# A message product of a graph layer on VectorE, made in two parts, one of them in PSUM

**Profiler page.** How to read it: one execution, slowest core, us unless ns; L and a number is a source line. 1 busy time by engine, 2 the same in 40 slices (tenths; PEclk the granted TensorE clock), 3 DMA queues, 4 the chain that set the end, 5 groups by cost and what they waited for, 6 DMA issues and landing times. The chain is left out here.

```text
span 5062.3 us, 106063 instructions
## 1 busy us (share of the span) xinstructions
PE 4198.0 (83%) x16426; PEld 2347.8 (46%) x16427; DVE 3760.5 (74%) x8164; ACT 3190.2 (63%) x10234; POOL 3444.4 (68%) x3493
## 2 busy tenths in 40 slices
PE   4888898788888888678888888888888888874898
PEld 3666555566666666522222222222222222254566
DVE  7666666788889888667877787888887888747223
ACT  5454433377777777367777777777777777774221
POOL 4777777777777777777777777777777777703500
PEclk9999999999999999889999999999999999995899
DMA  4444444444444444366666676667666766750000
GB/s 134 137 155 157 149 151 148 148 131 134 132 134 134 132 133 133 106 190 195 204 197 197 196 202 197 203 200 202 201 201 196 201 201 201 198 168 1 29 17 26
DMA packets 496922, 781.30 MB, mean 154 GB/s; under 512 B 165704, under 2 KB 269768, under 8 KB 496845
## 3 DMA queue, kind: packets, MB, share of 16 engines
q1 hardware_dynamic: 337100, 339.03, 25.5%
q0 software_dynamic: 159744, 441.38, 25.5%
HBM read 518.04 MB, written 262.02 MB: 154 GB/s over the span
## 5 line engine op out<-in xcount | busy, mean ns | idle before, releaser
L1248 POOL DMA_INDIRECT region_c<-y_d,scratch x1712 | 1742.4, 1018 | 545.2 <-issue 397.7
L1379 PE MATMUL ring<-region_c,scratch 128*128 128x512 f32 x3424 | 1723.1, 626 | 333.7 <-DVE region_c L1315 333.5
L545 POOL DMA_INDIRECT sorted_d<-scratch x1616 | 1590.3, 984 | 551.0 <-issue 499.6
L1047 PE MATMUL ring<-scratch 128*128 128x256 f32 x3232 | 902.6, 404 | 245.8 <-DVE scratch L636 153.0
L1379 PEld LDWEIGHTS ring<-region_c,scratch 128*128 128x128 f32 x3424 | 587.2, 191 | 973.4 <-issue 973.4
L1331 ACT ACTIVATE bank<-region_c,scratch 128x64 f32<-128x64 f32 x3424 | 957.1, 302 | 55.0 <-DMA region_c<-y_d,scratch 54.9
L1340 ACT ACTIVATE acc<-ring x857 | 505.0, 589 | 569.5 <-PE ring L1379 544.0
L1047 PEld LDWEIGHTS ring<-scratch 128*128 128x128 f32 x3232 | 579.1, 194 | 515.6 <-DVE scratch L636 221.8
L1277 DVE TENSOR_TENSOR region_c<-region_c,scratch 128x512 f32<-128x512 f32 x428 | 296.7, 693 | 452.9 <-DMA region_c<-y_d,scratch 452.8
L1331 ACT ACTIVATE scratch<-region_c,scratch 128x64 f32<-128x64 f32 x1712 | 573.6, 335 | 0.0
L1294 DVE TENSOR_TENSOR region_c<-region_c,scratch 128x768 f32<-128x768 f32 x428 | 422.5, 987 | 0.0
(11 more groups left out here) (316 smaller groups left out, 6262.1 us busy)
## 6 DMA issues: line engine op xcount, KB each, us to landing
scratch<-sorted_d SPq DMA_DIRECT2D x856, 262.0 KB, 3.4
region_c<-y_d,scratch POOLq DMA_INDIRECT x1712, 3.2
sorted_d<-scratch POOLq DMA_INDIRECT x1616, 2.6
region_c<-conv_d SPq DMA_DIRECT2D x49, 384.0 KB
conv_d<-acc SPq DMA_DIRECT2D x72, 256.0 KB
scratch<-in_a_dram SPq DMA_DIRECT2D x101, 64.0 KB
y_d<-acc SPq DMA_DIRECT2D x49, 128.0 KB
sc_d<-acc SPq DMA_DIRECT2D x49, 128.0 KB
```

What stands on the lines that cost most here:

```text
L545: pool.indirect_dma_start(e.sorted_d, bass.IndirectOffsetOnAxis(ap=idx[:, slot:slot + 1], axis=0), rows[:, slot], None).then_inc(put[slot] ...
L1047: mm = pe.matmul(bank_w[s][:, k * D:(k + 1) * D], h2T[h][:, q * P:(q + 1) * P], w3z[:, k], start=True, stop=True)
L1248: pool.indirect_dma_start(y[k][:, t], None, e.y_d, bass.IndirectOffsetOnAxis(ap=pay[k][:, t, DST:DST + 1].bitcast(U32), axis=0)).then_inc( ...
L1379: mm = pe.matmul(e.ring[:, bass.ds(now, 512)], hot[k][:, t], msg[k][:, t], start=False, stop=(t % 2 == 1), skip_group_check=True)
```

**Old kernel.**

- median of three runs: 5063.02 us (5052.22 to 5067.36)
- the profiled execution's own time: 5064.16 us, span 5062.3 us
- PE, DVE, ACT, POOL busy: 83%, 74%, 63%, 68% of the span
- granted TensorE clock, mean: 0.961
- DMA, mean over the span: 154 GB/s
- stretch 3000 to 3500 us: PE, DVE, ACT, POOL busy: 432.70, 403.81, 373.36, 382.59 us
- POOL gathers from 2700 us on, ns min / median / max: 941 / 946 / 1745

**Computes.**

```python
w = h @ fc_w3 * (1.0 / np.sqrt(64.0))
wA, wB, wC, wD = jnp.split(w, 4, axis=1)
es = ys[dst]
ev = yv[dst]
sh0 = edge_sh[:, :1]
sh1 = edge_sh[:, 1:]
m0a = wA * es * sh0
m0b = wD * jnp.einsum('eud,ed->eu', ev, sh1) * INV_SQRT3
m1a = wB[:, :, None] * es[:, :, None] * sh1[:, None, :]
m1b = wC[:, :, None] * ev * sh0[:, :, None]
mid_s = jnp.concatenate([m0a, m0b], axis=1)
mid_v = jnp.concatenate([m1a, m1b], axis=1)
ns = jax.ops.segment_sum(mid_s, src, num_segments=N)
nv = jax.ops.segment_sum(mid_v, src, num_segments=N)
```

**Change tried.**

`top` made blocks 0 and 7 of the message in one product of 512 elements per partition: the first 64 columns of `y` times the first two 64-wide weights. Block 7 was then only the factor that `raised` read, before `dot3` of the step wrote its own result over it. Now two products of 256 elements are made. The factor goes to `scaled`, in PSUM, in the free half of the bank that holds `whole`; block 0 goes to `msg` in SBUF as before. `raised` reads the factor from PSUM. The semaphore `prod` counts four a step.

```diff
-    whole = e.banks[TP + 3][:, 0:TP * MUL].rearrange("p (t u) -> p t u", t=TP)
+    whole, scaled = (e.banks[TP + 3][:, h * TP * MUL:(h + 1) * TP * MUL].rearrange("p (t u) -> p t u", t=TP)
+                     for h in range(2))
...
-                free(pool, prod, 3 * (s + 1 - TP) - 1)
+                free(pool, prod, 4 * (s + 1 - TP) - 1)
...
-                dve.tensor_tensor(blocks(k)[:, :, 0::7],
-                                  y[k][:, :, 0:MUL].rearrange("p t (o u) -> p t o u", o=1).broadcast_to([P, TP, 2, MUL]),
-                                  pay[k][:, :, 0:2 * MUL].rearrange("p t (x u) -> p t x u", x=2),
-                                  ALU.mult).then_inc(prod, 1)
+                dve.tensor_tensor(scaled, y[k][:, :, 0:MUL], pay[k][:, :, MUL:2 * MUL], ALU.mult).then_inc(prod, 1)
+                dve.tensor_tensor(blocks(k)[:, :, 0], y[k][:, :, 0:MUL], pay[k][:, :, 0:MUL], ALU.mult
+                                  ).then_inc(prod, 1)
...
-                dve.wait_ge(prod, 3 * s + 1)
+                dve.wait_ge(prod, 4 * s + 1)
                 dve.tensor_tensor(blocks(k)[:, :, 1:4],
-                                  blocks(k)[:, :, 7:8].broadcast_to([P, TP, 3, MUL]),
+                                  scaled.rearrange("p t (o u) -> p t o u", o=1).broadcast_to([P, TP, 3, MUL]),
...
-                dve.wait_ge(prod, 3 * s + 3)
+                dve.wait_ge(prod, 4 * s + 4)
```

**After the run.** The edit hardly moved the run time (-0.34%).

The changed kernel takes 5042.66 us (median of 6 runs, 5038.65 to 5050.04) against 5061.18 us for the kernel before (6 runs, 5052.22 to 5067.36): ratio 0.9966, 95% interval 0.9953 to 0.9979, or about 18 us less.

A forecast was written before the change was run, and what follows sets the result against it. GpSimd's gathers were taken to bound the phase, with VectorE mattering only by holding them. A saving of 26 us from splitting the first product plus a few us from the third gave 5035 us, range 4990 to 5080.

The forecast's parts named there:

- What bounds the phase: Whole phase: GpSimd's 1712 gathers set the pace at 1742.4 us; VectorE counts only by lengthening gathers.
- The 123 us of holds: All gathers: mean 0.07 us over the undisturbed time, 123 us over 428 steps, said to be all there is to win.
- The main cause of the gain: Third product, `raised`: reading its factor from PSUM, it no longer holds gathers; a few us in total.
- The gain from the split: First product in two halves: a gather slips in between, most is given back at `vectors`; 26 us gained.
- its rival: First product: gather held until both halves end, 0.75 instead of 0.69 us; 26 us more, 5089 us; slower given 0.19.
- the other side: Slower outcome at the first product: gather held through both halves, 0.06 us times 428, 26 us more; chance of slower 0.19.
- The sum: Whole kernel: 26 us from the split and a few us from the third product, forecast 5035 us.

**Why the prediction was right in its sum and wrong in two of its terms.**

A step of VectorE has three large products here: the first (64 columns of `y` times two weights, 512 elements, or two halves of 256 each after the change), the second, `vectors`, and the third, `raised`, of 768 each. A gather takes 0.946 us undisturbed; what it takes beyond that is called its hold.

**What bounds the phase: right.** GpSimd issues four gathers a step without a pause, 0.95 us each undisturbed and 0.30 us apart, and a product on VectorE with both inputs in SBUF holds a gather that starts inside it. The changed kernel with one more product of 512 elements in VectorE's idle time took 5048.5 us when one input of that product was in PSUM, and 5150.1 us when both were in SBUF, at equal VectorE time; the kernel before took 5072.9 us on that chip, so the extra product in its first form cost nothing that shows beside the gain. With an input of every large product in PSUM, the mean gather fell from 1003 to 945 ns. The 123 us of holds, which the prediction called all there is to win, could not be won in full: without any hold the kernel took 4998.9 us against 5060.2, only 61 us less, because the gathers then waited for their rows of the sorted table, and the idle time between them grew from 545.2 to 604.1 us. The Trainium skill states a rule that fits the holds in "SBUF — State Buffer", "Who interferes with whom": a VectorE instruction with two SBUF inputs contends with a GpSimd instruction that reads SBUF, and with at most one such input, outside some modes, it doesn't. The trace agrees: gathers were held by the products with two SBUF inputs (98.8 us in the changed kernel), and `raised` held none once it read PSUM.

**The main cause of the gain: right in kind, far too small.** The third product was said to hold gathers for a few us in all. In the trace it made 22.1 us of holds in the kernel before and none in the changed one. With that product alone reading PSUM, and the first one left whole, the kernel took 5025.3 us against 5060.2: 35 us less. That is the main cause of the measured gain, and alone it is about twice of it. Few gathers are held by the third product, 32 of 1712, but for up to 0.80 us, and two of them, through `vectors` as well, for 1.6 us; the gathers behind them come late and run into the second product, whose holds fell by another 13 us with them. The step that failed was to size the term by how few rows show such a hold.

**The gain from the split: wrong.** The prediction let the gather that starts 0.37 us after the first product slip in when the first half ends at 0.42 us, and held it back only in its rival. But the second half starts 0.343 us after the first, before the first has ended, and holds gathers like any product with both inputs in SBUF. In the changed kernel every gather that started up to 0.029 us after the second half did got through, and every one from 0.031 us on was held, unless the half was all but over. So the edge lies at 0.37 us, just where the one gather stood from which the prediction reasoned. In 139 of the 428 steps it started before that edge (0.03 to 0.37 us), in 246 after it (0.37 to 0.6 us). Mean durations of this gather and the next, in us, beside the kernel in which only the third product reads PSUM:

| this gather starts after the first product | whole product | two halves |
|---|---|---|
| 0.03 to 0.37 us | 1.224 + 0.956 = 2.180 | 0.979 + 1.225 = 2.204 |
| 0.37 to 0.6 us | 1.059 + 0.946 = 2.005 | 1.125 + 0.948 = 2.073 |

The gathers let in early save 0.25 us and the next one pays 0.27 us inside `vectors`: what was predicted to be given back mostly is given back wholly. The prediction's own numbers say this too. Its gather saves 0.20 us; the next would start at 1.62 us and end at 2.57, but is held to 2.77, 0.82 us after `vectors` ends at 1.95, and so pays 0.20. The gain of 0.06 us a step, the 26 us of the sum, was not worked out from them. The late ones pay 0.068 us more, as the halves end at 0.767 us instead of 0.693: 246 times 0.068 is 17 us, and the early ones add 139 times 0.024, 3 us. That is the mechanism of the other side, which the prediction had priced at 26 us, and it holds in 246 of 428 steps. By all gathers of the phase, the holds are 13.6 us more in the changed kernel (98.8) than with the third product alone (85.2), against 17 us between their times (5042.7 and 5025.3), which were taken on different occasions. With the split alone and the third product in SBUF, however, no such cost was seen (5057.4 against 5060.2, ratio 0.9995, interval 0.9985 to 1.0004). Why the two parts don't add up is open; the ten gathers that were held through the second and the third product in that kernel's profiled execution, against two in the kernel before and none in the changed one, show only that the pattern shifts.

**The sum.** Predicted were 26 us from the split and a few from the third product; the runs show about 35 from the third product and some 17 lost to the split. The measured 18 us came out near the forecast, and the right way, by luck: the two errors point opposite ways. Also, counted from the first gather of the phase, the gather held by the first product is the third of its four and not the last; the sum doesn't depend on it.

**What to carry to other kernels.**

Where GpSimd's indirect DMAs set the pace, look at their durations beside VectorE's timeline: every gather longer than the shortest is a price, and an operand moved to PSUM removes it at the same VectorE time. What it is worth ends where the gathers meet their next wait, here for their rows. Size a hold by the sum over the whole phase and not from a few steps, since rare long ones add up and delay what follows. Where the two engines run in a fixed phase, a gather let in early only meets the next product, so shortening one holder may gain nothing while the next one holds.

**What the runs showed of the hardware.**

- A product that writes PSUM but has both inputs in SBUF holds gathers as well: in the changed kernel the first half, which writes PSUM, held 47 gathers, and with its result in SBUF it held 41. What counts is the inputs.
- Whether a gather is held is decided by when it starts, to within about 0.03 us: in the changed kernel all that started up to 0.029 us after the second half of the first product got through, and all from 0.031 us on were held, except where the half was all but over. For the third product of the kernel before the edge lay between 0.018 and 0.025 us.
- A held gather ends 0.82 us after the product that held it. Of two such products back to back, it mostly gets in between them: of 48 that the first half met in the changed kernel, 47 did. But in the kernel with the split alone, ten gathers that started 0.001 to 0.012 us after the second product were held some 1.69 us, through the third as well.
- Once a gather is under way, a product that starts is not slowed: 0.95 us for the second product where it started 0.62 us into a gather. Only a product with both inputs in SBUF that starts together with a gather takes 0.05 us more: in the kernel before, the third product took 995 ns in the mean where a gather started within 0.06 us of it and 950 ns elsewhere; reading PSUM it took 951.
- With all holds gone, the gathers took 99.8 us less than in the changed kernel (1717.9 less 1618.1), and 57.0 us of it came back as idle time between them (604.1 less 547.1).
